# Two groups of 9 and 7 batches instead of 8 and 8, and later scatters, in a two-layer attention and mixture-of-experts kernel

**Profiler page.** One profiled execution on the slowest core, in us unless ns is written; L12 is line 12 of the kernel. 1 busy time (PEld: TensorE's weight loads), 2 busy tenths in 40 slices (PEclk: granted clock), 3 DMA queues, 4 the chain that ended last, 5 costly groups with the idle time before them and its releaser, 6 DMA issues. The chain is left out here.

```text
span 933.7 us, 24722 instructions
## 1 busy us (share of the span) xinstructions
PE 832.8 (89%) x6756; PEld 696.8 (75%) x6756; DVE 647.0 (69%) x2713; ACT 557.8 (60%) x2089; POOL 436.1 (47%) x755
## 2 busy tenths in 40 slices
PE   5788675999799999999999979989999999869993
PEld 4676565999677777877877867767777778669992
DVE  4888866666477677667677687766776776566665
ACT  2444344666476676766766656756776676546661
POOL 3333362777444444434344433684443443327762
PEclk9999786999899999999999989999999999979997
DMA  9910002222200000000000000002000000003135
GB/s 328 324 53 0 10 32 77 91 78 90 68 2 1 2 2 1 2 3 0 1 2 0 0 1 2 13 27 75 0 0 1 0 0 2 2 12 117 52 90 152
DMA packets 25936, 40.05 MB, mean 43 GB/s; under 512 B 4656, under 2 KB 17584, under 8 KB 24816
## 3 DMA queue, kind: packets, MB, share of 16 engines
q1 hardware_dynamic: 20848, 28.76, 9.5%
q0 software_dynamic: 4992, 10.27, 3.4%
HBM read 20.58 MB, written 18.43 MB: 42 GB/s over the span
## 5 line engine op out<-in xcount | busy, mean ns | idle before, releaser
L378 POOL TENSOR_SCALAR pb<-pb,rib 128x128 f32<-128x128 f32 x256 | 95.2, 372 | 309.4 <-DVE rib L789 308.7
L804 DVE CUSTOM_DVE_ANT_0 PS<-PS,CST 128x128 f32<-128x128 f32 (+1 forms) x512 | 167.6, 388 | 62.7 <-PE PS L1022 51.6
L503 ACT COPY qk<-PS 128x512 f32<-128x512 f32 x128 | 75.1, 587 | 156.7 <-PE PS L880 156.7
L473 ACT ACTIVATE yT<-PS,w1b 128x128 f32<-128x128 f32 x368 | 105.2, 368 | 66.8 <-PE PS L992 66.8
L840 DVE COPY pT<-PS 128x384 f32<-128x384 f32 x256 | 130.4, 550 | 1.8 <-PE PS L1033 1.7
L1022 PE MATMUL PS<-qk 64*128 64x128 f32 (+1 forms) x1024 | 121.1, 355 | 8.0 <-ACT pb L520 6.6
L520 ACT ACTIVATE pb<-PS,nbb 128x256 f32<-128x256 f32 x256 | 125.3, 490 | 0.0
L380 POOL TENSOR_SCALAR pb<-pb,rib 128x256 f32<-128x256 f32 x256 | 122.4, 478 | 0.0
L1033 PE MATMUL PS<-CST,pb 128*128 128x128 f32 x768 | 110.0, 276 | 10.7 <-POOL pb L380 9.9
L1043 PE MATMUL PS<-pT,vb 128*64 128x256 f32 (+1 forms) x1024 | 111.5, 339 | 0.0
L334 POOL DMA_INDIRECT yt_dram<-XY x92 | 93.3, 1014 | 36.5 <-DVE XY L737 19.0
(11 more groups left out here) (129 smaller groups left out, 1729.7 us busy)
## 6 DMA issues: line engine op xcount, KB each, us to landing
xs_dram<-XY SPq DMA_DIRECT2D x4, 1483.5 KB, 13.4
XY<-xs_dram SPq DMA_DIRECT2D x4, 1225.5 KB, 5.9
W1S<-in_W SPq DMA_DIRECT2D x1, 2048.0 KB, 21.0
W2S<-in_W SPq DMA_DIRECT2D x4, 512.0 KB, 7.2
out_dram<-X SPq DMA_DIRECT2D x8, 256.0 KB, 4.2
yt_dram<-XY POOLq DMA_INDIRECT x92, 2.4
XY<-xs_dram SPq DMA_DIRECT2D x4, 258.0 KB, 2.6
xs_dram<-TOK,POS POOLq DMA_INDIRECT x64, 2.3
```

Of the source, the lines that this page charges most:

```text
L378: nc.gpsimd.tensor_scalar(pb[:, hh % 4, 0:P], pb[:, hh % 4, 0:P], rib[:, hh % 4, 0:1], 1.0, ALU.mult, ALU.mult)
L473: last = nc.scalar.activation(hT[:, v, c, :], PS[:, v, c * P:(c + 1) * P], ACT.Gelu, bias=w1b1[:, v, F + c:F + c + 1])
L804: last = nc.vector.tensor_tensor_reduce(ps, ps, CST[:, m:m + c1 - c0], -SCALE_B, HIGHEST, ALU.add, ALU.min, nbb[:, hh % 4, c0 // P:c0 // P ...
```

**Starting point.**

| | us |
|---|---|
| median of 3 runs (lowest to highest) | 936.26 (935.93 to 937.33) |
| the profiled execution's own time | 935.86 |
| its span in the profile | 933.7 |
| TensorE busy | 832.8 (89%) |
| VectorE busy | 647.0 (69%) |
| ScalarE busy | 557.8 (60%) |
| GpSimd busy | 436.1 (47%) |
| 64 scatters on GpSimd (line 318) | 66.4 |
| 92 returns on GpSimd (line 334) | 93.3 |

**Reference program.**

```python
x = x + attn_a(layernorm(x))      # one head, rotary embedding, softmax
x = x + ffn(layernorm(x))         # layer 0
x = x + attn_b(layernorm(x))      # 16 heads of 64, causal
x = x + ffn(layernorm(x))         # layer 1
def ffn(x):
    logits = x @ Wr + br
    idx, probs = argmax(logits), softmax(logits)
    y = gelu(x @ W1[idx] + b1[idx]) @ W2[idx] + b2[idx]   # per token
    return y * probs[idx]
```

**Patch.** The groups become 9 and 7 batches (18 and 14 token tiles, 25 and 21 expert tiles; still 46 in all). The route of group 0 in layer 0 stays where it was. GpSimd scatters group 1 only when eight expert tiles of the layer are finished. In attention b the route of group 0 moves from before batch 10 to before batch 12, and its scatters, 18 instead of 16, from batch 11 to batch 15. In the last gather, that of group 1 in layer 1, the first of four pieces has 2 tiles instead of 4. The scratch `qks` moves to another buffer. The rest of the diff gives the operations of `route` the group's own sizes.

```diff
 GROUPS = 2
-GB = NB // GROUPS
-GT = GB * TPB
-NJ = GT + E - 1
-NL = GROUPS * NJ
+
+GBS = (9, 7)
+GB0 = (0, GBS[0])
+GTS = tuple(n * TPB for n in GBS)
+GT0 = (0, GTS[0])
+NJS = tuple(n + E - 1 for n in GTS)
+NJ0 = (0, NJS[0])
+GT, NJ = max(GTS), max(NJS)
+NL = sum(NJS)
+LASTQ = GT0[1] // 4
...
-LENT = 20
-XCHUNKS = ((0, 4), (4, NJ))
+LENT = NL - 3 - NJS[0]
+XCHUNKS = ((0, 4), (4, None))
...
+WARM = 8
...
-    second, tail = NJ // RING * RING, NL // RING * RING
+    second, tail = NJS[0] // RING * RING, NL // RING * RING
...
+def batches(k):
+
+    return NB * (k // GROUPS) + GB0[k % GROUPS] + GBS[k % GROUPS]
...
-        lent = XY[:, NJ:NL, :].rearrange("p j d -> p (j d)")
+        lent = XY[:, NJS[0]:NL, :].rearrange("p j d -> p (j d)")
...
-        qks = lent[:, 4 * TPB * M:4 * TPB * M + 2 * M]
...
+        qks = pT.rearrange("p a b -> p (a b)")[:, 0:2 * M]
...
             for k in range(4):
                 g = k % GROUPS
                 xsv = xs_dram[k].rearrange("(p j) d -> p j d", p=P)
-                sp.wait_ge(scattered[k], 16 * GT)
+                sp.wait_ge(scattered[k], 16 * GTS[g])
                 for c, (j0, j1) in enumerate(XCHUNKS):
-                    sp.dma_start(XY[:, g * NJ + j0:g * NJ + j1, :], xsv[:, j0:j1, :]).then_inc(xs_in[k][c], 16)
+                    j1 = NJS[g] if j1 is None else j1
+                    sp.dma_start(XY[:, NJ0[g] + j0:NJ0[g] + j1, :], xsv[:, j0:j1, :]).then_inc(xs_in[k][c], 16)
                 if k % 2 == 1:
                     for kk in (k - 1, k):
-                        sp.wait_ge(returned[kk], 16 * (NJ - LENT if kk == 1 else NJ))
+                        sp.wait_ge(returned[kk], 16 * (NJS[kk % GROUPS] - (LENT if kk == 1 else 0)))
                         if kk == 1:
                             sp.wait_ge(lent_returned, 16 * LENT)
-                        ytv = yt_dram[kk][0:NONE, :].rearrange("(t p) d -> p t d", p=P)
-                        t0 = GT * (kk % GROUPS)
-                        for q in range(4) if kk == 3 else (0,):
-                            a, b = (4 * q, 4 * q + 4) if kk == 3 else (0, GT)
+                        t0, gt = GT0[kk % GROUPS], GTS[kk % GROUPS]
+                        ytv = yt_dram[kk][0:gt * P, :].rearrange("(t p) d -> p t d", p=P)
+                        for q in range(8 - LASTQ) if kk == 3 else (0,):
+                            q4 = 4 * (LASTQ + q) - t0
+                            a, b = (max(q4, 0), q4 + 4) if kk == 3 else (0, gt)
                             sp.dma_start(TOK[:, t0 + a:t0 + b, 0:D], ytv[:, a:b, :]).then_inc(
                                 last_gathered[q] if kk == 3 else gathered[kk], 16)
...
             def scatter(k, t):
-                tile = GT * (k % GROUPS) + t
+                tile = GT0[k % GROUPS] + t
                 nc.gpsimd.indirect_dma_start(
                     out=xs_dram[k], out_offset=bass.IndirectOffsetOnAxis(ap=POS[:, tile:tile + 1], axis=0),
                     in_=TOK[:, tile, :], in_offset=None).then_inc(scattered[k], 16)
 
             def before_scatters(k):
                 pool.wait_ge(r_step, STEPS * (k + 1))
-                pool.wait_ge(r_tok, GB * (k + 1))
+                pool.wait_ge(r_tok, batches(k))
...
             def give_back(k):
 
-                for j in range(NJ):
+                for j in range(NJS[k % GROUPS]):
                     if k == 1 and j == LENT:
                         attn_b(0, 0)
-                    tile = NJ * (k % GROUPS) + j
-                    pool.wait_ge(f_y, NJ * k + j + 1)
+                    tile = NJ0[k % GROUPS] + j
+                    pool.wait_ge(f_y, NL * (k // GROUPS) + tile + 1)
                     nc.gpsimd.indirect_dma_start(
...
                     before_scatters(0)
-                for t in range(3 * (s - 14), min(3 * (s - 13), GT)):
+                for t in range(3 * (s - 14), min(3 * (s - 13), GTS[0])):
                     scatter(0, t)
             before_scatters(1)
-            for t in range(GT):
+            pool.wait_ge(f_y, WARM)
+            for t in range(GTS[1]):
                 scatter(1, t)
...
             def scatter2(h):
                 if h == 0:
                     before_scatters(2)
-                scatter(2, h)
+                for t in range(GTS[0] * h // H, GTS[0] * (h + 1) // H):
+                    scatter(2, t)
 
             give_back(0)
             give_back(1)
             peeled(attn_b, 1, 4)
-            turns(pool, attn_b, 4, 10)
-            attn_b(10, 0)
-            attn_b(11, 1, scatter2)
-            turns(pool, attn_b, 12, 16)
+            turns(pool, attn_b, 4, 14)
+            attn_b(14, 0)
+            attn_b(15, 1, scatter2)
             peeled(attn_b, 16, 18)
             before_scatters(3)
-            for t in range(GT):
+            pool.wait_ge(f_y, NL + WARM)
+            for t in range(GTS[1]):
                 scatter(3, t)
             give_back(2)
             give_back(3)
...
-            turns(act, attn_b, 4, 10)
+            turns(act, attn_b, 4, 12)
             route(2)
-            turns(act, attn_b, 10, 16)
...
-                dve.wait_ge(r_lg, GB * (k + 1))
+                dve.wait_ge(r_lg, batches(k))
...
-                                if fixed(j) and j == (kk * NJ if kk else j0):
+                                if fixed(j) and j == (NJ0[kk] if kk else j0):
...
-                        if fixed(s) and s in (0, GB):
-                            dve.wait_ge(gathered[s // GB], 16)
+                        if fixed(s) and s in GB0:
+                            dve.wait_ge(gathered[GB0.index(s)], 16)
...
             turns(dve, attn_b, 4, 8)
-            peeled(attn_b, 8, 10)
+            peeled(attn_b, 8, 12)
             route(2)
-            turns(dve, attn_b, 10, 16)
+            turns(dve, attn_b, 12, 16)
             peeled(attn_b, 16, 18)
             experts(1)
             dve.wait_ge(gathered[2], 16)
             for q in range(8):
-                if q >= 4:
-                    dve.wait_ge(last_gathered[q - 4], 16)
+                if q >= LASTQ:
+                    dve.wait_ge(last_gathered[q - LASTQ], 16)
...
-            pe.wait_ge(f_y, 2 * NJ)
+            pe.wait_ge(f_y, NL)
             pe.wait_ge(b_wl, 5)
             peeled(attn_b, 1, 4)
-            turns(pe, attn_b, 4, 10)
+            turns(pe, attn_b, 4, 12)
             route(2)
-            turns(pe, attn_b, 10, 16)
+            turns(pe, attn_b, 12, 16)
```

More of the change, by code:

```diff
@@ L45 @@
 C_SCAN = C_E8 + E
-C_TILE = C_SCAN + E * GT
+C_TILE = C_SCAN + E * sum(GTS)
 C_W = C_TILE + NJ * E
@@ L119, in sem @@
             return ctx.enter_context(nc.semaphore(name))
-        xs_dram = [nc.dram_tensor(f"xs_dram{k}", [P * NJ, DI], F32, kind="Internal").ap() for k in range(4)]
+        xs_dram = [nc.dram_tensor(f"xs_dram{k}", [P * NJS[k % GROUPS], DI], F32, kind="Internal").ap() for k in range(4)]
         yt_dram = [nc.dram_tensor(f"yt_dram{k}", [NONE + P * NJ, D], F32, kind="Internal").ap() for k in range(4)]
@@ L197, in build @@
         r_ps = sb("r_ps", [P, 2 * E * GT])
-        r_hot = sb("r_hot", [P, E, GT], BF16)
-        r_inc = sb("r_inc", [P, E, GT])
-        r_exc = sb("r_exc", [P, E, GT])
+        r_hot = sb("r_hot", [P, E * GT], BF16)
+        r_inc = sb("r_inc", [P, E * GT])
+        r_exc = sb("r_exc", [P, E * GT])
         r_cnt = sb("r_cnt", [P, E], I32)
@@ L266, in _ @@
             for k in range(4):
-                sp.dma_start(xs_dram[k].rearrange("(p j) d -> p j d", p=P), XY[:, 0:NJ, :]).then_inc(s_xs0, 16)
+                sp.dma_start(xs_dram[k].rearrange("(p j) d -> p j d", p=P), XY[:, 0:NJS[k % GROUPS], :]).then_inc(s_xs0, 16)
             sp.dma_start(W1S[:, :, 0:F], W1.rearrange("e d f -> d e f")).then_inc(s_w1, 16)
@@ L452, in route @@
                 act.wait_ge(r_step, STEPS * k + SHIFT_STEP)
-                nc.scalar.activation(r_ex[:, :, :], r_sh[:, :, :], ACT.Exp).then_inc(r_exp, 1)
+                nc.scalar.activation(r_ex[:, 0:GTS[k % GROUPS], :], r_sh[:, 0:GTS[k % GROUPS], :], ACT.Exp).then_inc(r_exp, 1)
             def experts(layer):
@@ L539, in _ @@
             peeled(attn_b, 1, 4)
-            turns(act, attn_b, 4, 10)
+            turns(act, attn_b, 4, 12)
             route(2)
-            turns(act, attn_b, 10, 16)
+            turns(act, attn_b, 12, 16)
             peeled(attn_b, 16, 18)
@@ L654, in route, with e_t @@
                 g = k % GROUPS
-                t0 = g * GT
-                lg = LG[:, t0:t0 + GT, :]
+                t0, gt, nj = GT0[g], GTS[g], NJS[g]
+                lg = LG[:, t0:t0 + gt, :]
+                scan0 = C_SCAN + E * GT0[g]
+                mx, best, den, pos, posi, rtile, tilef = (
+                    r_[:, 0:gt] for r_ in (r_mx, r_best, r_den, r_pos, r_posi, r_tile, r_tilef))
+                sh, ex, eq = (r_[:, 0:gt, :] for r_ in (r_sh, r_ex, r_eq))
+                hot, inc, exc = (r_[:, 0:E * gt] for r_ in (r_hot, r_inc, r_exc))
+                ps, cmp, te = r_ps[:, 0:2 * E * gt], r_cmp[:, 0:nj, :], r_te[:, 0:nj]
```

(64 more changed lines are left out.)

**Forecast.** The prediction took TensorE as the bound while the experts run, with GpSimd's queue as what moves. Its sum was 936.3 + 2.5 + 1.0 + 2.5 - 1.5 - 0.8 = 940.0 us, between 935.0 and 943.5.

**Outcome.** The kernel now needs 1.8% more time.

The changed kernel takes 953.56 us (median of 8 runs, 952.28 to 955.28) where the kernel before, run beside it, takes 936.34: 1.0183 times as long (95% interval 1.0168 to 1.0198), 17.2 us slower. The profiled execution spans 953.1 us, 19.4 more than that of before.

What follows compares the result with a forecast made beforehand.

Steps and rivals of the forecast that it cites:

- terms for the groups: Start of layer 0 and last gather: two more scatters in the last batch's step +2.5; 14 tiles instead of 16, -0.8.
- terms for the waits: End of layer 1 +1.0; rstd of attention b's first batch in layer 0 +2.5; VectorE free of scatters during first tiles -1.5.
- GpSimd's queue at the end of layer 1: End of layer 1: 14 scatters, then 46 returns end at 920.3 against 919.3 behind the last tile; GpSimd no longer catches up, +1.0.
- The rstd behind the returns in layer 0: Layer 0: rstd of attention b's first batch stands behind 43 returns ending 3 us later than tiles allow; some hides, +2.5.
- Two more scatters ahead of the first expert stage: Start of layer 0: the last batch's step has three scatters instead of one, and the first token copy awaits the load, +2.5.
- The gain of 1.5 us from scatters held back: First expert tiles of each layer: VectorE is free of scatters while they run, an estimated 0.75 a layer, -1.5.
- The shorter last gather: Last gather: it has 14 tiles instead of 16, -0.8.
- Attention b: Attention b: its 18 scatters cost what 16 did, since they only move; no term in the sum.

**Why the prediction was right in direction and wrong in size.**

Forecast were 940.0 us, 935.0 to 943.5, from 936.3; measured were 953.6. **The main cause is the wait for eight finished tiles ahead of the scatters of group 1: without the two waits the changed kernel takes 942.25 us, 11.3 less, and the kernel before with nothing but these waits takes 955.89, 18.5 more.** Of the rest, 3.0 to 4.4 us come with the address of a scratch buffer, and about 1.9 us from the groups and the moved scatters together. The prediction's terms for the groups (+2.5 and -0.8) come to +1.7, near the 1.9 that these took alone (0.6 to 3.9 by the interval); its terms for the waits (+1.0, +2.5 and -1.5) come to +2.0 where 11.3 were measured, and it had none for the address. What failed is its price of the waits.

- **GpSimd's queue at the end of layer 1: right mechanism, sized at 1.0, measured about 5.** The prediction put 14 scatters and 46 returns one after another behind the eighth tile and saw that GpSimd would not catch up. It took 1.25 us an issue, from 16 issues in a 20 us stretch. Such a count is uncertain by one, and the profile before had better: 1.014 us a return on average and 0.30 us of issue before it (17.6 us in 58 gaps), 1.31. Measured were 1.33, and over 60 issues the 0.08 us make 4.8 us. The last return starts 5.6 us after the last tile instead of 0.6, VectorE waits 5.6 us for the last gather, and from the last tile to the end it is 20.0 us against 15.1 without the waits. This is the largest part of the step that failed. A backlog is a difference of two large numbers, and an error in the pace is multiplied by the length of the queue.
- **The load of group 1: left out.** The scatters begin later, so the sorted tokens of group 1 come later too. The prediction moved them to their new time and never asked when the 26th tile, the first of group 1, needs them. VectorE waited 3.3 us for them in the two layers together; TensorE's gaps from 200 to 220 and from 880 to 900 are 1.7 and 1.0 us. In the kernel before with only the waits added, where the 24th tile already needs them and 16 scatters come first, VectorE waited 14.3 us, and this was the way in which the waits cost time there: its last return started 0.6 us after the last tile, so that queue had caught up. The larger first group softens this wait and leaves the end of the queue in its place: 11.3 us against 18.5.
- **The rstd behind the returns in layer 0: right, sized at 2.5, measured 3.6 to 4.3.** The small operation that attention b's first batch needs stood behind 43 returns in GpSimd's queue. VectorE's idle time there went from 0.65 to 4.21 us; without the waits it is 0.65 again, and attention b starts 4.3 us earlier. The 14 scatters and 43 returns took 1.31 us each, not 1.25; part of the 4.3 is the late load of group 1 (2.1 us of VectorE's wait in this layer).
- **Two more scatters ahead of the first expert stage: right, +2.5 forecast.** VectorE's wait for the loaded tokens went from 0.31 to 2.91 us, +2.6, and stayed at 3.0 when the waits for eight tiles were gone. Ahead of that load the last three scatters start at 148.8, 150.3 and 151.5 us, where the kernel before has a single one at 141.4. No run took these two scatters alone away.
- **The gain of 1.5 us from scatters held back: not there.** The prediction estimated 0.75 us a layer and named no row for it. TensorE was busy 9.45 of 10 us with GpSimd silent and 9.43 us with 7.63 us of scatters beside it. From the first finished tile of layer 0 to the eighth it took 13.8 us with the scatters held back and 13.9 without the waits. The gaps in those first tiles did not come from the scatters.
- **The shorter last gather: right.** With the groups changed, the waits left out and the scratch 28 bytes later, the time from the last tile to the end is 15.1 us against 15.7, -0.6 where -0.8 was forecast.
- **Attention b: right.** From its first batch to its last logits it takes 573.8 us in the changed kernel, 573.4 in the kernel before, and 572.6 with the waits left out and the scratch 28 bytes later.
- **The scratch `qks`: not in the sum.** The prediction took its new place for neutral. GpSimd's multiplication that reads it takes 1.27 us instead of 1.09, sixteen times, which is 2.8 us if every one lies on the path. With the scratch 28 bytes later in the same buffer it took 1.09 us and the kernel 4.4 us less (3.0 us less where the waits were gone too). With it back in its old buffer, whose free end had moved with the groups, it took 1.26 us and nothing was won: the address, not the buffer. How the rest of the 3.0 to 4.4 us comes about is open: in the traces with the slow multiplication the clock granted to TensorE from 20 to 30 us was 0.83 or 0.66, with the fast one 1.00 in three of four, and most of the later end of attention a is there by its first logits. Which addresses are slow stays open too: four were seen, two fast at 60 modulo 64 bytes, two slow at 32 and at 4, worked out from the buffers' sizes and an assumed start of each at a multiple of 32 bytes.

Taken one after another, 937.4 for the kernel before, +1.9 for groups and scatters, +3.0 for the address and +11.3 for the waits make 953.6. These are the steps between four measured kernels, so they have to add up; what they show is the order of size. How the 1.9 are made up stays open. In the single trace of that kernel 3.7 us are there at the last logits of attention a, where the granted clock was 0.83 from 20 to 30 us against 1.00 in the kernel before, 2.4 come up to the first finished tile, and 2.3 are given back by the end.

**What to carry to other kernels.**

A wait put in front of a queue's work delays all that stands behind it in that queue. List that work with the time by which each piece is needed, here a load, one small rstd and the last return. Take the pace of a backlogged queue from the duration of one operation and the gap before the next, not from a count in a short stretch, and ask whether the queue can catch up before the end: here 1.33 us an issue against about 1.9 us a tile was not enough over the 38 tiles left. Then look at what starts late for the same reason on the other side, here the load: which of the two costs more changed with the size of the groups. When a size changes, buffers laid out behind it move too; compare the duration of every instruction that reads them.

**What the runs showed of the hardware.**

GpSimd's multiplication of two 128x512 f32 inputs took 1.09 us or 1.27 us (medians of 16 in each kernel), by where in SBUF one of its inputs started: 28 bytes further on in the same buffer it took 1.09 us instead of 1.27. GpSimd's indirect DMAs, one after another, started every 1.33 us over 60 of them, where the shortest steps were 1.26. The Trainium skill, page GPSIMD Engine Reference, section Elementwise — side-by-side cycle accounting, puts a two-input operation at about 2.6 cycles an element, since both reads share one port; at the 1.2 GHz of its own example 512 elements are an estimated 1.11 us. The fast case agrees with it (1.09 us); the slow one, 1.27 us, is not covered there.
